# A two-group LSTM recurrence on one core: TensorE's order inside a step, with the output product and the filler round moved

## The chip, the cores and the metric

The kernel runs on 1 core of a Trainium2 chip. The metric is the device time in microseconds (us) of one execution; lower is better. It is written in Bass: each engine has its own instruction stream, executed in the written order, and the streams are tied together only by semaphores (`wait_ge`, `then_inc`). TensorE is PE in the profile (its weight loads PEld), VectorE is DVE, ScalarE is ACT, GpSimd is POOL and SyncE is SP.

## The reference, cut to what matters

128 images of 16 patches go through a patch embedding, a banded attention and a mixture of 8 LSTM experts of which each token takes 2. The part that the change touches is the experts' recurrence over the 128 images as a sequence:

```python
def step(carry, xt):
    h, c = carry
    gates = xt @ Wi + h @ Wh + b            # 128 -> 512, per expert
    i_, f_, g_, o_ = jnp.split(gates, 4, axis=-1)
    c = sigmoid(f_) * c + sigmoid(i_) * tanh(g_)
    h = sigmoid(o_) * tanh(c)
    return ((h, c), h @ Wo + bo)            # output product, per expert
...
y = jnp.einsum('ken,nk,keno->no', mask, rw, out)    # weighted by the router, summed over experts
```

Sequence length S is 128, a step has 16 tokens (PATCHES), H = 128, E = 8 experts, K = 2 choices.

## The kernel before

After embedding, attention and routing (the first 156 us of the span) comes the recurrence: 128 steps, each dependent on the last. The 8 experts are split into two groups g = 0 and 1 of four experts, and the two groups run half a step apart, so that one group's elementwise work lies beside the other's products. A group has 4 experts x 2 choices x 16 tokens = 128 rows of state.

The gates of group g at step s are a PSUM bank of 128 x 512. They are summed from six passes of TensorE. A pass is four matmuls, one for each expert, that run side by side in four column groups of the array (128 x 32 weights, 512 columns streamed). Three passes come from the input (`from_inputs`, L384: pass 0, 1 and 2 by its argument; they need only `xm_ready`, the masked input) and three from the hidden state (`from_hidden`, L397: two from its high half, `h16[..., 0, :]`, which need `h_ready`, and the last from the low half, which needs `low_ready`). The last one reports `gates_ready`.

From there the loop of one group goes: ACT takes tanh of three gates (L560, 128x384) and of the fourth (L560, 128x128); DVE forms the two products (L838, `products`) and the new cell (L845, `cell`); ACT takes tanh of the cell (L565); DVE forms the new hidden state in rows (L855, `state_row`, `row_ready`); TensorE turns it with a 128x128 f32 transpose (`turn`, L407) into PSUM; ACT copies the high half of it to f16 (L570, `state_high`, `h_ready`) and DVE the rest (L861, `state_low`, `low_ready`), and the hidden passes of the next step can run.

Off this loop, DVE weights the turned state by the router (L871) and makes the masked input two steps ahead (L882, `masked_input`); POOL sums the choices into `ring` (L957). When 8 steps are in the ring, `output(t, e)` (L427) multiplies the 128 tokens of body t by the output weights of expert e, one expert in each step, from step 9 on; it is one f32 matmul in the code and two pairs of weight load and matmul in the trace. When all 8 experts have been summed, DVE adds the result (L895, `add_output`) at the end of every eighth step, and SP stores the tile.

The order on DVE in step s is: row of group 0, L871 of group 1, products of group 1, low half of group 0, cell of group 1, masked input, row of group 1, products and cell of group 0, low half of group 1, L871 of group 0. On ACT it is: gates of group 0, high half of group 1 (of the step before), cell of group 0, three gates of group 1, high half of group 0, fourth gate of group 1, cell of group 1.

Everything is ordered by hand; no scheduler reorders it. TensorE's order in one step is the loop that the change edits, and a "filler" below means an input pass, which can run at any time once the masked input is there.

Of the kernel before, what the change touches and what calls it, by code (L numbers as in the profile page):

```python
# [13 lines left out]
IMAGES = 128  # L14
# [27 lines left out]
UNROLL = P // PATCHES  # L42
# [10 lines left out]
def vit_moe_lstm_kernel(nc, patches, tok_w, tok_b, qkv_w, proj_w, proj_b, router_w, router_b,  # L53
                        w_in, w_hid, gate_b, w_out, out_b, consts, out):
    with ExitStack() as ctx:
# [189 lines left out]
        def _(pe):  # L245
# [128 lines left out]
            def gates(g, par):  # L374
                return gate_bank[g][par]

            def from_inputs(g, s, par, passes=range(3)):

                pe.wait_ge(S["xm_ready"], s + 1)
                for n in passes:  # L380
                    part, w = ((0, IN_HI), (0, IN_LO), (1, IN_HI))[n]
                    for q in range(4):
                        e = 4 * g + q
                        pe.matmul(gates(g, par)[32 * q:32 * q + 32], xm[:, par, part, 32 * e:32 * e + 32],  # L384
                                  w16[:, e, w, :], start=n == 0, stop=False)

            def from_hidden(g, s, par, passes=range(3)):

                for n in passes:
                    part, w = ((0, HID_HI), (0, HID_LO), (1, HID_HI))[n]  # L390
                    if n == 0:
                        pe.wait_ge(pair["h_ready"][g], s + 1)
                    if n == 2:
                        pe.wait_ge(pair["low_ready"][g], s + 1)
                    for q in range(4):
                        e = 4 * g + q
                        m = pe.matmul(gates(g, par)[32 * q:32 * q + 32], h16[:, 1 - par, part, 32 * e:32 * e + 32],  # L397
                                      w16[:, e, w, :], start=False, stop=n == 2)
                if n == 2:
                    m.then_inc(pair["gates_ready"][g], 1)  # L400

            def turn(g, s):

                pe.wait_ge(pair["row_ready"][g], s + 1)
                if s > 0:
                    pe.wait_ge(pair["hc_done"][g], s)
                pe.transpose(turned[g][:, 0:P], h_row[:, g, :], ident).then_inc(pair["tr_ready"][g], 1)  # L407
# [9 lines left out]
            def output(t, e):  # L417

                half = t % 2
                if e % 4 == 0:  # L420
                    pe.wait_ge(pair["mixed"][e // 4], t * UNROLL + (UNROLL + 1))
                if e == 0:
                    if t < 2:
                        pe.wait_ge(S["bias_added"], NSUPER)
                    else:
                        pe.wait_ge(S["y_ready"], t - 1)
                m = pe.matmul(y_bank[half], ring[:, e, half * P:(half + 1) * P], wo[:, e, :],  # L427
                              start=e == 0, stop=e == EXPERTS - 1)
                if e == EXPERTS - 1:
                    m.then_inc(S["y_psum"], 1)  # L430

            from_inputs(0, 0, 0, (0,))
            for s in range(-1, IMAGES):
                if s > UNROLL:
                    t, e = (s - UNROLL - 1) // UNROLL, (s - UNROLL - 1) % UNROLL
                    output(t, e)
                if s == 0:
                    pe.wait_ge(S["bias_added"], 2)
                if s >= 0:
                    turn(0, s)  # L440
                par = (s + 1) % 2
                if s + 1 < IMAGES:
                    from_inputs(0, s + 1, par, (1, 2))
                    from_hidden(0, s + 1, par)
                    from_inputs(1, s + 1, par, (0,))
                if s + 2 < IMAGES:
                    from_inputs(0, s + 2, 1 - par, (0,))
                if s >= 0:
                    turn(1, s)
                if s + 1 < IMAGES:  # L450
                    from_inputs(1, s + 1, par, (1, 2))
                    from_hidden(1, s + 1, par)
            output(BODIES - 2, EXPERTS - 1)
            for e in range(EXPERTS):
                output(BODIES - 1, e)
# [563 lines left out]
```

## Time and profile before

| | us |
|---|---|
| median of 3 runs | 644.39 (643.88 to 646.03) |
| the profiled execution's own time | 642.09 |
| its span (first to last instruction) | 639.9 |
| PE busy | 589.0 (92%) |
| DVE busy | 492.7 (77%) |
| ACT busy | 377.0 (59%) |
| POOL busy | 110.4 (17%) |
| DMA, mean over the span | 65 GB/s |

Times in rows are counted from the span's start. A line number is that of the kernel. "x4" or "x12" is a number of instructions of one kind that the view has merged; the time shown is the start of the first and the whole length. The time in brackets is how long the engine had been idle, and what ended that. PE's ends are modelled by the profiler and include the pipeline's latency, so neighbouring matmuls overlap in it: starts are the safer thing to compare.

### The profile page before, as it was taken

How to read it: one execution, taken by the hardware profiler on the slowest of the kernel's cores; microseconds unless marked ns; L12 is line 12 of the kernel's file. 1: busy time of each engine (PE TensorE's matmuls, PEld its weight loads, DVE VectorE, ACT ScalarE, POOL GpSimd, SP SyncE). 2: the span in 40 equal slices, each digit the busy share in tenths (PEclk: the TensorE clock that was granted, in tenths of full speed). 3: DMA queues.
4: the chain of work that ended last, by engine and by line, in shares of the span. 5: the costliest groups of instructions: out<-in, count | busy, mean ns of one | idle time of the engine just before them, and what ended most of it. 6: DMA issues, size and time to landing. Idle time of an engine off the chain costs nothing.

```text
span 639.9 us, 19889 instructions
## 1 busy us (share of the span) xinstructions
PE 589.0 (92%) x7984; PEld 244.0 (38%) x7984; DVE 492.7 (77%) x1684; ACT 377.0 (59%) x1116; POOL 110.4 (17%) x288
## 2 busy tenths in 40 slices
PE   6967882868999999999999999999999999999997
PEld 2433541546223333333333333333333333333333
DVE  0576677775888888888888888888888888888885
ACT  1233763322566666666666666666666666666664
POOL 1380000000111111112112112112111111211211
PEclk9987787775999999999999999999999999999999
DMA  8950000003121221121212111222212121122120
GB/s 295 395 184 2 1 1 3 2 1 68 29 52 56 62 61 56 52 55 50 70 59 60 50 56 51 62 67 58 56 51 56 53 71 58 56 51 55 51 66 20
DMA packets 34251, 41.63 MB, mean 65 GB/s; under 512 B 7256, under 2 KB 19816, under 8 KB 34160
## 3 DMA queue, kind: packets, MB, share of 16 engines
q1 hardware_dynamic: 34160, 40.37, 20.6%
q8 instruction: 63, 1.03, 0.7%
q14 instruction: 28, 0.23, 0.1%
HBM read 39.12 MB, written 1.25 MB: 63 GB/s over the span
## 4 chain that ended last, share of the span: by engine, by line
PE 85%; DVE 8%; issue 3%; ACT 3%; DMA 1%; SPq 0%; POOL 0%; DVEq 0%
PE quad L384 30%; PE quad L397 26%; PE quad L427 8%; PE quad L407 7%; PE quad L268 4%; PE quad L341 1%; PE quad L334 1%; PE quad L369 1%; ACT w L488 1%; PE quad L310 1%; DVE mix L655 1%; DVE bn L679 1%; PE quad L350 1%; DMA work<-in_patches_dram 1%; ACT work L560 1%
## 5 line engine op out<-in xcount | busy, mean ns | idle before, releaser
L384 PE MATMUL quad<-w,xm 128*32 128x512 f16 x3072 | 241.2, 386 | 0.0
L397 PE MATMUL quad<-w,h 128*32 128x512 f16 x3072 | 218.8, 383 | 0.0
L560 ACT ACTIVATE work<-quad 128x384 f32<-128x384 f32 (+1 forms) x512 | 182.0, 382 | 58.8 <-PE quad L397 55.4
L957 POOL TENSOR_TENSOR mix<-hc 128x64 f32<-128x64 f32 x256 | 88.8, 347 | 471.7 <-DVE hc L871 458.9
L838 DVE SCALAR_TENSOR_TENSOR work<-work 128x256 f32<-128x256 f32 x256 | 109.4, 427 | 77.8 <-ACT work L560 77.7
L565 ACT ACTIVATE work<-work 128x128 f32<-128x128 f32 x256 | 79.7, 311 | 95.8 <-DVE work L845 95.8
L397 PEld LDWEIGHTS quad<-w,h 128*32 128x32 f16 x3072 | 57.6, 94 | 159.6 <-ACT h L570 80.5
L384 PEld LDWEIGHTS quad<-w,xm 128*32 128x32 f16 x3072 | 57.9, 95 | 81.4 <-DVE xm L882 44.2
L407 PE MATMUL quad<-cst,work 128*128 128x128 f32 x256 | 77.4, 302 | 3.2 <-DVE work L855 2.9
L855 DVE SCALAR_TENSOR_TENSOR work<-work 128x128 f32<-128x128 f32 x256 | 74.6, 292 | 6.5 <-ACT work L565 1.1
L570 ACT ACTIVATE h<-quad 128x128 f16<-128x128 f32 x254 | 70.3, 277 | 11.3 <-PE quad L407 0.8
L845 DVE SCALAR_TENSOR_TENSOR work<-work 128x128 f32<-128x128 f32 x256 | 73.3, 286 | 4.4
L871 DVE TENSOR_TENSOR hc<-quad,work 128x128 f32<-128x128 f32 x256 | 72.3, 283 | 0.3 <-issue 0.3
L861 DVE TENSOR_TENSOR h<-quad,h 128x128 f16<-128x128 f32 x254 | 72.0, 283 | 0.4 <-ACT h L570 0.4
L427 PE MATMUL quad<-wo,mix 128*128 128x128 f32 x256 | 60.5, 323 | 0.0
L882 DVE TENSOR_TENSOR xm<-xT,work 127x512 f16<-127x512 f16 x128 | 53.4, 418 | 0.0
L407 PEld LDWEIGHTS quad<-cst,work 128*128 128x128 f32 x256 | 35.9, 140 | 36.1 <-DVE work L855 35.7
L427 PEld LDWEIGHTS quad<-wo,mix 128*128 128x128 f32 x256 | 37.6, 188 | 27.3 <-issue 27.1
L275 PE MATMUL quad<-tokw 128*128 128x512 f32 x48 | 25.8, 683 | 10.2 <-ACT work L515 10.2
L268 PE MATMUL quad<-work,tokw 128*128 128x512 f32 x24 | 14.1, 746 | 6.3 <-DMA work<-in_patches_dram 6.3
L679 DVE BATCH_NORM_STATS2 bn<-quad 128x6 f32<-128x128 f32 x16 | 3.5, 286 | 20.0 <-PE quad L252 20.0
L275 PEld LDWEIGHTS quad<-tokw 128*128 128x128 f32 x48 | 10.5, 234 | 20.8 <-issue 20.8
(137 smaller groups left out, 326.0 us busy)
## 6 DMA issues: line engine op xcount, KB each, us to landing
work<-scr_c SPq DMA_DIRECT2D x64, 256.0 KB, 3.2
work<-scr_m SPq DMA_DIRECT2D x64, 128.0 KB, 3.3
work<-in_patches_dram SPq DMA_DIRECT2D x4, 768.0 KB, 9.9
mix<-in_patches_dram SPq DMA_DIRECT2D x4, 768.0 KB, 11.0
w<-in_w_in_dram SPq DMA_DIRECT2D x1, 2048.0 KB, 13.4
mix<-in_w_in_dram SPq DMA_DIRECT2D x1, 2048.0 KB, 18.4
w<-in_w_hid_dram SPq DMA_DIRECT2D x1, 2048.0 KB, 19.2
out_dram<-h SPq DMA_DIRECT2D x16, 64.0 KB, 2.9
```

The costliest lines, as they stand in the source:

```text
L384: pe.matmul(gates(g, par)[32 * q:32 * q + 32], xm[:, par, part, 32 * e:32 * e + 32], w16[:, e, w, :], start=n == 0, stop=False)
L397: m = pe.matmul(gates(g, par)[32 * q:32 * q + 32], h16[:, 1 - par, part, 32 * e:32 * e + 32], w16[:, e, w, :], start=False, stop=n == 2)
L407: pe.transpose(turned[g][:, 0:P], h_row[:, g, :], ident).then_inc(pair["tr_ready"][g], 1)
L427: m = pe.matmul(y_bank[half], ring[:, e, half * P:(half + 1) * P], wo[:, e, :], start=e == 0, stop=e == EXPERTS - 1)
L560: act.activation(gt[:, g, gates], gate_bank[g][par][:, gates], ACT.Tanh, scale=unscaled).then_inc(pair[ready][g], 1)
L565: act.activation(thc[:, g, :], gt[:, g, 4 * P:5 * P], ACT.Tanh, scale=0.5).then_inc(pair["thc_ready"][g], 1)
L838: dve.scalar_tensor_tensor(out=prod[:, g, :].rearrange("p (a u) -> p a u", u=P), in0=gt[:, g, 0:2 * P].rearrange("p (a u) -> p a u", u=P), ...
L845: dve.scalar_tensor_tensor(out=gt[:, g, 4 * P:5 * P], in0=prod[:, g, P:], scalar=0.5, in1=prod[:, g, 0:P], op0=ALU.mult, op1=ALU.add).then ...
L855: dve.scalar_tensor_tensor(out=h_row[:, g, :], in0=gt[:, g, 3 * P:4 * P], scalar=1.0, in1=thc[:, g, :], op0=ALU.add, op1=ALU.mult).then_in ...
L861: dve.tensor_tensor(h16[:, s % 2, 1, cols(g)], turned[g][:, 0:P], h16[:, s % 2, 0, cols(g)], ALU.subtract).then_inc(pair["low_ready"][g], 1)
L871: dve.tensor_tensor(hc[:, cols(g)], turned[g][:, 0:P], cst_s[:, half, in_half * SEQ + g * HALF:in_half * SEQ + (g + 1) * HALF], ALU.mult). ...
L957: pool.tensor_tensor(ring[:, 4 * g:4 * g + 4, at:at + PATCHES], by_choice[:, :, 0, :], by_choice[:, :, 1, :], ALU.add).then_inc(pair["mixe ...
```

## The change

Only TensorE's instruction stream is edited, and only the order within a step. All instructions stay, none is added, and no wait is added or taken away; each wait goes along with the instruction that it guards.

- `output(t, e)` goes from the head of the step, in front of `turn(0, s)`, to just behind `turn(1, s)`.
- Input pass 1 of group 1 goes from behind `turn(1, s)` to in front of it.
- Input pass 0 of group 0 for step s + 2 (the filler round) goes from in front of `turn(1, s)` to the end of the step, behind group 1's hidden passes.

```diff
             for s in range(-1, IMAGES):
-                if s > UNROLL:
-                    t, e = (s - UNROLL - 1) // UNROLL, (s - UNROLL - 1) % UNROLL
-                    output(t, e)
+                par = (s + 1) % 2
                 if s == 0:
                     pe.wait_ge(S["bias_added"], 2)
                 if s >= 0:
                     turn(0, s)
-                par = (s + 1) % 2
                 if s + 1 < IMAGES:
                     from_inputs(0, s + 1, par, (1, 2))
                     from_hidden(0, s + 1, par)
-                    from_inputs(1, s + 1, par, (0,))
+                    from_inputs(1, s + 1, par, (0, 1))
+                if s >= 0:
+                    turn(1, s)
+                if s > UNROLL:
+                    t, e = (s - UNROLL - 1) // UNROLL, (s - UNROLL - 1) % UNROLL
+                    output(t, e)
+                if s + 1 < IMAGES:
+                    from_inputs(1, s + 1, par, (2,))
+                    from_hidden(1, s + 1, par)
                 if s + 2 < IMAGES:
                     from_inputs(0, s + 2, 1 - par, (0,))
-                if s >= 0:
-                    turn(1, s)
-                if s + 1 < IMAGES:
-                    from_inputs(1, s + 1, par, (1, 2))
-                    from_hidden(1, s + 1, par)
             output(BODIES - 2, EXPERTS - 1)
```

## Rows read from the trace of the kernel before

**Rows 1.** The page's chain that ended last, shares by engine.

```profile
PE 85%; DVE 8%; issue 3%; ACT 3%; DMA 1%; SPq 0%; POOL 0%; DVEq 0%
```

**Rows 2.** The turns' weight loads in 108 steps with an output product: count, durations, first and last start.

```profile
L407 PEld LDWEIGHTS quad<-cst,work x217: 137/139/144, 206.6 to 607.1; 128*128 128x128 f32 x109
```

**Rows 3.** Timeline, group 0's turn in two steps, four steps apart, without an output product.

```profile
177.15 0.14 PEld L407 LDWEIGHTS quad<-cst,work 128*128 128x128 f32 x1 [0.36 <-DVE work L855]
...
191.74 0.14 PEld L407 LDWEIGHTS quad<-cst,work 128*128 128x128 f32 x1 [0.36 <-DVE work L855]
```

**Rows 4.** Timeline of one step with an output product, what belongs to group 0.

```profile
391.47 0.10 PEld L397 LDWEIGHTS quad<-w,h 128*32 128x32 f16 x4 [0.36 <-DVE h L861]
391.59 0.29 DVE L855 SCALAR_TENSOR_TENSOR work<-work 128x128 f32<-128x128 f32 x1
...
391.80 0.30 PEld L427 LDWEIGHTS quad<-wo,mix 128*128 128x128 f32 x2 [0.23 <-issue]
...
392.01 0.14 PEld L407 LDWEIGHTS quad<-cst,work 128*128 128x128 f32 x1
...
392.12 0.27 PE L407 MATMUL quad<-cst,work 128*128 128x128 f32 x1
...
392.32 0.62 PE L384 MATMUL quad<-w,xm 128*32 128x512 f16 x8
392.43 0.28 ACT L570 ACTIVATE h<-quad 128x128 f16<-128x128 f32 x1
...
392.77 0.83 PE L397 MATMUL quad<-w,h 128*32 128x512 f16 x12
...
393.65 0.66 ACT L560 ACTIVATE work<-quad 128x384 f32<-128x384 f32 x2
...
394.63 0.29 DVE L845 SCALAR_TENSOR_TENSOR work<-work 128x128 f32<-128x128 f32 x1
...
394.84 0.28 DVE L861 TENSOR_TENSOR h<-quad,h 128x128 f16<-128x128 f32 x1
...
395.72 0.14 PEld L407 LDWEIGHTS quad<-cst,work 128*128 128x128 f32 x1
```

**Rows 5.** Timeline of the same step, what belongs to group 1.

```profile
391.92 0.49 ACT L560 ACTIVATE work<-quad 128x384 f32<-128x384 f32 x1 [0.36 <-PE quad L397]
...
392.44 0.43 DVE L838 SCALAR_TENSOR_TENSOR work<-work 128x256 f32<-128x256 f32 x1 [0.36 <-ACT work L560]
...
392.78 0.28 DVE L861 TENSOR_TENSOR h<-quad,h 128x128 f16<-128x128 f32 x1
392.99 0.28 DVE L845 SCALAR_TENSOR_TENSOR work<-work 128x128 f32<-128x128 f32 x1
...
393.66 0.10 PEld L384 LDWEIGHTS quad<-w,xm 128*32 128x32 f16 x4 [0.34 <-DVE xm L882]
393.99 0.14 PEld L407 LDWEIGHTS quad<-cst,work 128*128 128x128 f32 x1 [0.23 <-DVE work L855]
...
394.25 0.61 PE L384 MATMUL quad<-w,xm 128*32 128x512 f16 x8
394.36 0.28 ACT L570 ACTIVATE h<-quad 128x128 f16<-128x128 f32 x1
...
394.70 0.88 PE L397 MATMUL quad<-w,h 128*32 128x512 f16 x12
```

**Rows 6.** Timeline of the end, where output products follow group 1's last turn.

```profile
635.00 0.14 PEld L407 LDWEIGHTS quad<-cst,work 128*128 128x128 f32 x1 [1.76 <-DVE work L855]
...
635.17 2.49 PE L427 MATMUL quad<-wo,mix 128*128 128x128 f32 x18
...
635.61 1.86 PEld L427 LDWEIGHTS quad<-wo,mix 128*128 128x128 f32 x16 [0.24 <-POOL mix L957]
```

**Rows 7.** Timeline, DVE in a step that adds a finished output tile.

```profile
402.65 0.28 DVE L895 TENSOR_TENSOR h<-quad,h 128x128 f32<-128x128 f32 x1
402.85 0.28 DVE L855 SCALAR_TENSOR_TENSOR work<-work 128x128 f32<-128x128 f32 x1
```

## The prediction

> **What bounds the kernel now.** The page's chain of what ended last gives PE 85% [rows 1]. Read alone, that says: TensorE is full, reordering it can't help. The timeline says otherwise. In a step TensorE starts 12 passes, two turns and one output product. Two passes take 0.45 us (the eight matmuls from 394.25, then the next at 394.70 [rows 5]), so 12 take 2.7; a turn is some 0.2 to 0.26, the output product 0.22. That is about 3.4 of a step of 3.71, and the turns show it: group 1's is released by DVE's row, after 0.23 us of idle weight loading [rows 5]. So I read the step as loops of latency, with TensorE's order deciding who is late.
>
> The length of a step comes from the turns' weight loads: 108 steps in 607.1 - 206.6 = 400.5 us, 3.708 each [rows 2]. The first steps of the recurrence have no output product (it starts at step 9), and there four steps take 191.74 - 177.15 = 14.59, 3.648 each [rows 3]. This is the experiment that the kernel makes for us: deleting the output product outright, in the old order, is worth 0.06 us a step. Steps 9 to 127 have one, 119 of them, so 7.1 us is the most that hiding it can give unless the loops themselves get shorter.
>
> Two loops have to be followed. I write T0 and T1 for the weight loads of the two turns, h for the start of group 0's third hidden pass and L for that of group 1's.
>
> *Group 1 alone.* T1 to its hidden passes: 393.99 to 394.70, 0.71. Two passes to L: 0.44. L to its tanh: 391.47 to 391.92, 0.45. Tanh to its next turn: 391.92 to 393.99, 2.07 (on the way L838, L861 of the other group and L845 start one behind the other on DVE) [rows 4, 5]. Sum 3.67. It really takes 3.71, so this loop has 0.04 of slack: L should come at 394.70 + 0.44 = 395.14, and comes one step after 391.47, at 395.18, because the low half of group 1 (DVE, 394.84) stood behind group 0's cell (394.63) [rows 4].
>
> *Group 0, through group 1's low half.* T0 to the copy 0.42 (392.01 to 392.43), copy to hidden passes 0.34 (392.77), two passes to h 0.44 (393.21), h to L 1.97 (395.18), L to T0 0.54 (395.72). Sum 3.71 [rows 4]: this one binds.
>
> In it sits the output product. Group 0's row ends at 391.59 + 0.29 = 391.88; a released load starts some 0.06 later (L861 ends at 395.12, the load of L stands at 395.18), so the turn could start at 391.94. It starts at 392.01, and its matmul at 392.12, behind the output's second one. Then the copy starts 0.42 after T0, where group 1's, with nothing in front, starts 0.37 after T1 (393.99 to 394.36) [rows 4, 5]. So 0.07 + 0.05 = 0.12 of the loop is the output product's.
>
> **The change part by part.** No instruction and no wait is added or lost.
>
> *Output product out of the head of the step.* Loop 0 loses the 0.05 between T0 and the copy for certain: T0 to h becomes 0.71 + 0.44 = 1.15, as for group 1. The 0.07 it would lose too, if nothing else stood there.
>
> *The filler round takes that place.* It is one pass behind L: it starts at L + 0.22. What is the earliest load of 128-column weights behind a pass of 32-column matmuls? The output product shows it: its load has no wait in this step, yet starts at 391.80, 0.33 after the pass at 391.47, with 0.23 idle put down to nothing ("issue") [rows 4]. So T0 comes at L + 0.22 + 0.33 = L + 0.55, no earlier than now (0.54). Released by its row alone it would come at L + 0.47. Loop 0 after: 1.15 + 1.97 + 0.55 = 3.67.
>
> The Trainium skill, "TensorEngine Tiling (Array Packing)", section Key Properties, has the rule that changing the tiling mode, not just the tile, drains the engine. That agrees with the 0.33 against 0.22 between two passes. It speaks against this edit, since a switch is set directly before the turn. Without such a drain loop 0 would be 3.59, the step would still be set by group 1's loop, and the time would be 0.4 us lower than the sum below; the count of switches per step, four, stays.
>
> *Filler's own wait.* In its old place it waited for the masked input (0.34 idle, DVE L882 [rows 5]). At its new place (L + 0.22, 395.40) that input is 1.7 us old: no wait. It was hidden anyway, in front of a turn that DVE released.
>
> *Pass 1 of group 1 in front of its turn.* TensorE then has from h: pass 0, pass 1, switch: T1 no earlier than T0 + 1.15 + 0.22 + 0.22 + 0.33 = 1.92. Group 1's tanh stands 0.10 before T0 (L + 0.45 against L + 0.55), its turn 2.07 later, at T0 + 1.97. Hidden, by 0.05. Without that cover it would delay the turn one for one.
>
> *Output product behind group 1's turn.* It must fit beside ACT's copy, for the hidden passes start 0.71 after T1 by h_ready. The end of the trace has the same neighbours: load of the turn 635.00, first output matmul 635.17, so 0.17; outputs follow each other by 0.11 (16 loads in 1.86) [rows 6]; from the last matmul of a 128-column product to a pass 0.20 (392.12 to 392.32 [rows 4]); then the one remaining input pass, 0.23. Sum 0.17 + 0.11 + 0.20 + 0.23 = 0.71. It just fits: 0 by this, and the old content of the window (0.26 + 0.45) was 0.71 too. The switch from an output product to a pass isn't in the trace. Bounds: 0.20 from the turn, 0.33 from the switch the other way. I take 0.20, as both are 128x128 f32 matmuls followed by the same pass. A gain is excluded, since h_ready stays at 0.71.
>
> *Those who wait for it.* Each eighth output product reports y_psum. DVE's add at the end of that step comes behind L871, some 0.2 after 394.84, that is T0 + 3.0; the product is done by about T1 + 0.6, T0 + 2.6. POOL's wait for it stands behind the same L871. Neither is late. The product's inputs in the ring are a step and more old.
>
> *Steps that add a tile.* L895 takes 0.20 of DVE in front of group 0's row [rows 7]: the row starts three times 0.20 after the low half instead of 0.46 (394.84 to 391.59 + 3.71), 0.14 late. T0 has 0.08 of room (L + 0.55 against L + 0.47); 0.06 remains, and as both loops are now equally long it may not be made up. 14 such steps: 0 to 0.8 us, I take 0.4. Before, the same lateness merely took the place of the output product's.
>
> *Sum.* Both loops come to 3.67; read to the third digit by the 3.648 of [rows 3], which is group 1's loop without an output product, plus one or two hundredths of lateness, 3.665. Gain 3.708 - 3.665 = 0.043, times 119 = 5.1, less 0.4: 4.7 us. Steps without an output product, the 156 us ahead of the recurrence and the end (it waits for POOL at 635.61 [rows 6]) stay. The profiled execution took 642.09 for a span of 639.9, so its span would be 635.2 and its time 637.4; the median of the runs is 2.3 above the profiled one, and I forecast on the median: 644.39 - 4.7 = 639.7.
>
> **The rivals.** *Group 0's turn stays as late as it was (no change).* T0 isn't earlier against L even in my sum; all of the gain is the 0.05 between T0 and the copy. If a load behind a drain is exposed like the output product's, the copy comes 0.42 after T0 and loop 0 is 3.72. For: behind its own switch the output product took 0.32 from its load to the turn's matmul (391.80 to 392.12 [rows 4]), 0.10 more than its two matmuls at 0.11 [rows 6]. Against: group 1's turn follows a filler pass by just 0.33 today (393.66 to 393.99) and its copy comes 0.37 later [rows 5]. Time 644.4, with 643 to 646 for halves of it.
>
> *The output product delays group 1's hidden passes (slower).* If its switch back to passes costs 0.33, the passes start 0.13 later, group 1's loop is 3.80, 0.09 over today: 119 x 0.09 = 10.7, 655. It decides from 0.04 on (3.67 + 0.04 = 3.71). For: the window has no slack at all. Against: a turn, equal in shape, switches in 0.20.
>
> *The full 0.06 (faster still).* If everything fits without a hundredth of loss, the step is 3.648: 7.1 us, 637.3. This is the lower end of the forecast.
>
> **How the numbers follow.** Likeliest case, a step of 3.65 to 3.68: 0.77, its own range 637.2 to 641.5. Group 0's turn as late as before: 0.14. Group 1 delayed: 0.09. A change under 0.3%, 1.9 us, can't be told from none. So faster 0.77, same 0.14, slower 0.09. The range reaches over the no-change case and leaves out the slow one: 637.2 to 644.7.
>
> **What would show it.** Right: the turns' loads 3.66 to 3.67 apart; the copy (L570) 0.37 after both turns' loads; L427 0.17 behind group 1's turn, its pass 0.48 behind it; T0 0.33 behind the filler pass with an idle "issue" before it. Wrong: group 1's hidden passes more than 0.75 after T1, waiting for no ACT copy; or T0 later than L + 0.58; or steps of 3.73 and more where a tile is added, not made up after.

## The result, and the profile after

| | before | changed |
|---|---|---|
| median of 20 runs, us | 643.74 | 636.77 |
| ratio, 95% interval | | 0.9919 (0.9895 to 0.9944) |
| profiled execution's span, us | 639.9 | 634.3 |

The medians are over all 20 runs, the ratio leaves out disturbed ones of either kernel, and so isn't the quotient of the two. The kernel became faster by 0.8%, 643.74 x 0.0081 = 5.2 us; 4.7 were forecast. By the ratio, the 644.39 that the forecast started from becomes 639.2, for 639.7 forecast. The changed kernel's own median, 636.77, lies 0.4 us under the lower end of the stated range (637.2); single runs of either kernel scatter over 10 us and more (635.68 to 649.50 before, 631.53 to 641.34 changed), so the medians can't carry a reading of half a microsecond. The step itself can be read far more sharply than that. The turns' weight loads in the same 108 steps (columns as in [rows 2]):

```profile
L407 PEld LDWEIGHTS quad<-cst,work x217: 137/138/142, 204.3 to 600.2; 128*128 128x128 f32 x109
```

395.9 / 108 = 3.666 us a step, where it was 3.708 [rows 2]. This mean has 13 steps in it that add a finished tile; the forecast of 3.665 was for a step that adds none, with the tiles' loss taken off separately. Four such steps in a row, by group 0's turn in the timeline:

```profile
409.57 0.14 PEld L407 LDWEIGHTS quad<-cst,work 128*128 128x128 f32 x1 [0.42 <-DVE work L855]
...
424.20 0.14 PEld L407 LDWEIGHTS quad<-cst,work 128*128 128x128 f32 x1 [0.42 <-DVE work L855]
```

14.63 / 4 = 3.658 each. The timeline of one step, first what belongs to group 0, as [rows 4]:

```profile
387.02 0.10 PEld L397 LDWEIGHTS quad<-w,h 128*32 128x32 f16 x4 [0.31 <-DVE h L861]
...
387.25 0.39 PE L384 MATMUL quad<-w,xm 128*32 128x512 f16 x4
...
387.57 0.14 PEld L407 LDWEIGHTS quad<-cst,work 128*128 128x128 f32 x1 [0.42 <-DVE work L855]
...
387.94 0.28 ACT L570 ACTIVATE h<-quad 128x128 f16<-128x128 f32 x1
...
388.26 0.12 PEld L397 LDWEIGHTS quad<-w,h 128*32 128x32 f16 x8 [0.32 <-ACT h L570]
388.27 0.82 PE L397 MATMUL quad<-w,h 128*32 128x512 f16 x12
...
390.68 0.10 PEld L397 LDWEIGHTS quad<-w,h 128*32 128x32 f16 x4 [0.32 <-DVE h L861]
...
390.91 0.39 PE L384 MATMUL quad<-w,xm 128*32 128x512 f16 x4
...
391.23 0.14 PEld L407 LDWEIGHTS quad<-cst,work 128*128 128x128 f32 x1 [0.42 <-DVE work L855]
```

What to see: the filler (387.25) stands where the output product stood, and the turn's load comes 0.32 behind it, 0.55 behind group 1's third hidden pass (387.02). That is no earlier than before (0.54 [rows 4]). The copy comes 0.37 after the load, where it took 0.42. Group 0's loop: 0.37 + 0.33 + 0.44 to h at 388.71, 1.97 to 390.68, 0.55 to 391.23: 3.66. The bracket of the turn names DVE's row, but that row ended at 387.43 (next fence); 0.06 later the load could have gone, and it went 0.08 after that. The bracket names who was last by semaphore, and here TensorE itself was later.

The same timeline, what belongs to group 1, as [rows 5], with the row of group 0:

```profile
387.14 0.29 DVE L855 SCALAR_TENSOR_TENSOR work<-work 128x128 f32<-128x128 f32 x1
...
387.48 0.49 ACT L560 ACTIVATE work<-quad 128x384 f32<-128x384 f32 x1 [0.37 <-PE quad L397]
...
389.55 0.14 PEld L407 LDWEIGHTS quad<-cst,work 128*128 128x128 f32 x1 [0.52 <-DVE work L855]
...
389.72 0.39 PE L427 MATMUL quad<-wo,mix 128*128 128x128 f32 x2
389.92 0.28 ACT L570 ACTIVATE h<-quad 128x128 f16<-128x128 f32 x1
390.03 0.10 PEld L384 LDWEIGHTS quad<-w,xm 128*32 128x32 f16 x4
...
390.24 0.12 PEld L397 LDWEIGHTS quad<-w,h 128*32 128x32 f16 x8
390.26 0.82 PE L397 MATMUL quad<-w,h 128*32 128x512 f16 x12
...
391.13 0.49 ACT L560 ACTIVATE work<-quad 128x384 f32<-128x384 f32 x1 [0.36 <-PE quad L397]
```

Behind the turn (389.55): output product at 0.17, input pass at 0.48, hidden passes at 0.71, and the copy at 0.37. The load of these hidden passes (390.24) has no idle time in front of it, where group 0's (388.26, fence above) has 0.32 until ACT's copy: the weights of the input pass were loaded just before, at 390.03, and the two are level. The window is full and costs next to nothing.

A step that adds a finished tile:

```profile
398.06 0.28 DVE L895 TENSOR_TENSOR h<-quad,h 128x128 f32<-128x128 f32 x1
...
398.26 0.28 DVE L855 SCALAR_TENSOR_TENSOR work<-work 128x128 f32<-128x128 f32 x1
...
398.59 0.14 PEld L407 LDWEIGHTS quad<-cst,work 128*128 128x128 f32 x1 [0.47 <-DVE work L855]
```

The trace has this group's turn before at 394.89: 3.70. In the old order such a step was longer too (3.75 to 3.76), but the next one was 3.66 and made it up; now the 13 steps are some 0.05 longer (one of them 0.08) and none behind them is shorter, 0.6 us in all.

The span fell by 5.6 and the recurrence doesn't account for all of it. From group 0's turn of step 9 to that of step 127 it was 195.48 to 633.10 = 437.6, and is now:

```profile
193.34 0.14 PEld L407 LDWEIGHTS quad<-cst,work 128*128 128x128 f32 x1 [0.42 <-DVE work L855]
...
625.75 0.14 PEld L407 LDWEIGHTS quad<-cst,work 128*128 128x128 f32 x1 [0.36 <-DVE work L855]
```

432.4, so 5.2 less. What stood ahead was 2.1 shorter (195.48 to 193.34), and the end from there 1.7 longer (6.8 to 8.5). The former isn't the change's: in the 13 traces of this document the recurrence's first turn comes between 156.9 and 162.6, with 159.5 and 160.3 for the same changed kernel. The stretches view of the end (length, busy time and instructions of each engine, granted clock of TensorE, DMA) of the kernel before, and of the changed one:

```profile
633.10:639.90 6.80, 2.99 (x22) 2.37 (x21) 2.06 (x8) 0.88 (x3) 1.01 (x4) 1.00 0.07 19
```

```profile
625.70:634.30 8.60, 4.61 (x22) 4.11 (x22) 2.28 (x8) 0.97 (x3) 1.14 (x4) 0.80 0.05 15
```

The clock (1.00 is the upper level, 2.4 GHz) was at its lower level, 1.2 GHz, for part of the end. Whether that belongs to the change was tested below.

### The profile page after: what moved, and what is told of

The parts are those of the page before. It is cut to its first block, busy times and chain, and to the rows that moved or that the text cites. A ratio compares the mean times of both kernels' runs of the same rounds, so it can differ in the third digit from the quotient of the medians.

```text
span 634.3 us, 19889 instructions
## 1 busy us (share of the span) xinstructions
PE 581.1 (92%) x7984; PEld 239.2 (38%) x7984; DVE 493.4 (78%) x1684; ACT 372.5 (59%) x1116; POOL 111.6 (18%) x288
## 4 chain that ended last, share of the span: by engine, by line
PE 86%; DVE 6%; issue 4%; ACT 2%; DMA 2%; SPq 0%; DVEq 0%
PE quad L384 30%; PE quad L397 26%; PE quad L407 12%; PE quad L427 5%; PE quad L268 4%; PE quad L275 2%; PE quad L341 1%; PE quad L334 1%; PE quad L310 1%; ACT w L488 1%; DVE bn L679 1%; DMA work<-in_patches_dram 1%; PE quad L350 1%; PE quad L294 1%; PE quad L297 1%
## 5 line engine op out<-in xcount | busy, mean ns | idle before, releaser
L384 PE MATMUL quad<-w,xm 128*32 128x512 f16 x3072 | 257.4, 384 | 0.5 <-DVE xm L882 0.5
L397 PE MATMUL quad<-w,h 128*32 128x512 f16 x3072 | 212.3, 381 | 0.3
L407 PE MATMUL quad<-cst,work 128*128 128x128 f32 x256 | 84.1, 328 | 5.7 <-DVE work L855 3.0
L384 PEld LDWEIGHTS quad<-w,xm 128*32 128x32 f16 x3072 | 69.6, 95 | 46.3 <-issue 1.6
L427 PE MATMUL quad<-wo,mix 128*128 128x128 f32 x256 | 49.9, 285 | 0.0
L427 PEld LDWEIGHTS quad<-wo,mix 128*128 128x128 f32 x256 | 45.3, 222 | 0.0
```

## The experiments

All edits are small. "Changed" is the kernel after; the time of a step is read from each kernel's own trace, over the same 108 steps (12 to 120), and is good to about 0.001. Each ratio is to runs of the kernel before on the same chip, whose medians were 641.64 to 643.38.

| label | edit | step, us | median, us | ratio to before (95%) |
|---|---|---|---|---|
| (before) | | 3.708 | 643.74 | |
| (changed) | | 3.666 | 636.77 | 0.9919 |
| u1_output_first | changed, output back at the head | 3.925 | 667.39 | 1.0392 (1.0322 to 1.0462) |
| u2_pass1_behind | changed, pass 1 back behind turn 1 | 3.872 | 661.22 | 1.0321 (1.0241 to 1.0401) |
| u3_filler_before | changed, filler back before turn 1 | 3.765 | 648.62 | 1.0106 (1.0040 to 1.0172) |
| s1_output_alone | before, output moved alone | 3.869 | 661.44 | 1.0321 (1.0241 to 1.0402) |
| s2_pass1_alone | before, pass 1 moved alone | 3.831 | 654.90 | 1.0219 (1.0094 to 1.0345) |
| s3_filler_alone | before, filler moved alone | 3.924 | 664.76 | 1.0373 (1.0264 to 1.0483) |
| d2_output_twice | changed, output product issued twice | 3.881 | 663.24 | 1.0332 (1.0264 to 1.0399) |
| n0_two_of_eight | changed, 6 of 8 output products left out | 3.664 | 636.95 | 0.9917 (0.9866 to 0.9969) |
| f0_no_filler | changed, filler left out | 3.658 | 637.55 | 0.9889 (0.9791 to 0.9988) |
| a0_changed_again | changed, unedited | 3.663 | 635.18 | 0.9885 (0.9779 to 0.9990) |
| m1_tile_add_later | changed, tile's addition moved on DVE | 3.658 | 636.97 | 0.9878 (0.9788 to 0.9969) |

**Undo one move of the three.**

```diff
+                if s > UNROLL:
+                    t, e = (s - UNROLL - 1) // UNROLL, (s - UNROLL - 1) % UNROLL
+                    output(t, e)
                 par = (s + 1) % 2
...
-                if s > UNROLL:
-                    t, e = (s - UNROLL - 1) // UNROLL, (s - UNROLL - 1) % UNROLL
-                    output(t, e)
```

> The changed order, with the output product alone put back at the head of the step. Theory (two latency loops, TensorE's order decides who is late): from group 1's third hidden pass, filler pass 0.22, switch 0.33, two output matmuls 0.21, so the turn's load at L + 0.76 instead of L + 0.55, and the copy 0.42 behind it instead of 0.37. Loop 0 is 0.42 + 0.34 + 0.44 + 1.97 + 0.76 = 3.93 a step, 0.22 over the kernel before: 644 + 26 = 670 us. Rival (the three moves are independent of one another, and the gain is a sum of theirs): the filler and pass 1 moved, which cost nothing, the output product as before: a step of 3.71, 644 us.

```diff
-                    from_inputs(1, s + 1, par, (0, 1))
+                    from_inputs(1, s + 1, par, (0,))
...
-                    from_inputs(1, s + 1, par, (2,))
+                    from_inputs(1, s + 1, par, (1, 2))
```

> The changed order, with input pass 1 of group 1 alone put back behind its turn. Theory: the window between the turn and the hidden passes then holds 0.17 + 0.11 + 0.20 + 0.23 + 0.22 = 0.93 us against 0.71 for the copy, so group 1's loop becomes 3.67 + 0.22 = 3.89 a step, 0.18 over the kernel before: 644 + 21 = 665 us. Rival (the gain is the output product leaving the head, and what stands around group 1's turn has slack): a step of 3.67, 638 us.

```diff
                     from_inputs(1, s + 1, par, (0, 1))
+                if s + 2 < IMAGES:
+                    from_inputs(0, s + 2, 1 - par, (0,))
                 if s >= 0:
                     turn(1, s)
...
-                if s + 2 < IMAGES:
-                    from_inputs(0, s + 2, 1 - par, (0,))
```

> The changed order, with the filler round alone put back in front of group 1's turn. Theory: group 0's turn is no longer held by the filler's switch, but TensorE has three passes and a switch between h and group 1's turn, 0.66 + 0.33 = 0.99; a loop over TensorE: tanh of group 1 to h 1.20 (through group 0's low half on DVE), 0.99 to the turn, 0.71 + 0.44 to L, 0.45 to the tanh: 3.79 a step, 0.08 over the kernel before, 644 + 10 = 654 us. Rival (the filler in front of the turn was hidden, as in the kernel before, and its new place only costs, by the switch in front of group 0's turn): a step of 3.65 to 3.67, 636 to 638 us.

Measured: 667, 661 and 649 us, against 670, 665 and 654 by the theory and 644, 638 and 637 by the rivals. All three rivals fall. The change took 0.042 off a step; undoing one of its moves adds 0.099 to 0.259, so each undo ends above the kernel before. The timeline of u1 at the head of a step shows the terms one by one:

```profile
402.38 0.10 PEld L397 LDWEIGHTS quad<-w,h 128*32 128x32 f16 x4 [0.40 <-DVE h L861]
...
402.61 0.39 PE L384 MATMUL quad<-w,xm 128*32 128x512 f16 x4
...
402.93 0.30 PEld L427 LDWEIGHTS quad<-wo,mix 128*128 128x128 f32 x2 [0.42 <-issue]
...
403.14 0.14 PEld L407 LDWEIGHTS quad<-cst,work 128*128 128x128 f32 x1
...
403.56 0.28 ACT L570 ACTIVATE h<-quad 128x128 f16<-128x128 f32 x1 [0.24 <-PE quad L407]
```

402.38 to 403.14 is 0.76, as forecast, and the copy is 0.42 behind the load. The timeline of u2 behind group 1's turn:

```profile
402.00 0.14 PEld L407 LDWEIGHTS quad<-cst,work 128*128 128x128 f32 x1 [0.72 <-DVE work L855]
...
402.17 0.39 PE L427 MATMUL quad<-wo,mix 128*128 128x128 f32 x2
...
402.37 0.28 ACT L570 ACTIVATE h<-quad 128x128 f16<-128x128 f32 x1
...
402.49 0.61 PE L384 MATMUL quad<-w,xm 128*32 128x512 f16 x8
...
402.93 0.82 PE L397 MATMUL quad<-w,h 128*32 128x512 f16 x12
```

The copy is there at 0.37, the hidden passes start at 0.93 instead of 0.71: TensorE is what they wait for.

u3 is the one whose size was least sure: 3.765 for 3.79. Its timeline in front of group 1's turn:

```profile
403.91 0.82 PE L384 MATMUL quad<-w,xm 128*32 128x512 f16 x12
...
404.65 0.14 PEld L407 LDWEIGHTS quad<-cst,work 128*128 128x128 f32 x1 [0.34 <-DVE work L855]
```

The three passes and the switch take 0.74 from the first of them, 0.96 with the pass before (0.22), where 0.99 was summed from rounded terms. DVE is named in the bracket again, though three passes stood in the way: over the steps of this trace the load stands 0.46 behind the start of DVE's row, where in the changed kernel it stands 0.35 behind.

**One move alone, from the kernel before.** The edits are the same three, each applied to the old order.

```diff
-                if s > UNROLL:
-                    t, e = (s - UNROLL - 1) // UNROLL, (s - UNROLL - 1) % UNROLL
-                    output(t, e)
...
                 if s >= 0:
                     turn(1, s)
+                if s > UNROLL:
+                    t, e = (s - UNROLL - 1) // UNROLL, (s - UNROLL - 1) % UNROLL
+                    output(t, e)
```

> The kernel before with only the output product moved, from the head of the step to behind group 1's turn; filler and pass 1 as before. Theory: the window behind the turn holds the product and two passes, 0.93 us against 0.71, group 1's loop is 3.87 to 3.89 a step, 119 x 0.17 = 20 us slower than before: 664 us. Rival (the output product leaving the head is the gain, the other two moves are by-work): 637 to 640 us.

```diff
-                    from_inputs(1, s + 1, par, (0,))
+                    from_inputs(1, s + 1, par, (0, 1))
...
-                    from_inputs(1, s + 1, par, (1, 2))
+                    from_inputs(1, s + 1, par, (2,))
```

> The kernel before with only pass 1 of group 1 moved in front of its turn, where the filler still stands; output product at the head. Theory: a loop over TensorE: L to T0 0.54, T0 to h 1.20, three passes and the switch to T1 0.99, T1 to L 1.15: 3.88 a step, 20 us slower than before: 664 us. Rival (TensorE has slack in front of group 1's turn, since the turn waits for DVE): 644 us.

```diff
-                if s + 2 < IMAGES:
-                    from_inputs(0, s + 2, 1 - par, (0,))
...
                     from_hidden(1, s + 1, par)
+                if s + 2 < IMAGES:
+                    from_inputs(0, s + 2, 1 - par, (0,))
```

> The kernel before with only the filler round moved to the end of the step, in front of the output product. Theory: L to T0 is 0.76 (filler 0.22, switch 0.33, two output matmuls 0.21), loop 0 is 0.42 + 0.34 + 0.44 + 1.97 + 0.76 = 3.93 a step, 26 us slower than before: 670 us. Rival (the filler is hidden wherever it stands): 644 us.

Measured: 661, 655 and 665 us (steps of 3.869, 3.831 and 3.924) against 664, 664 and 670. Every move by itself makes the kernel 2 to 4% slower, and of the orders tried only the three together make it faster. Each ratio here rests on two runs, and that of s2 reaches down to 1.0094; the steps, 0.12 to 0.22 longer than the 3.708 before, are clear. s2 missed by 0.05 a step: in its trace the loop over TensorE is 0.53 + 1.19 + 0.97 + 1.14 = 3.83, while I had added 0.54, 1.20, 0.99 and 1.15. Four terms, each 0.01 to 0.02 too high, were added up as if exact.

**The window behind group 1's turn: double its content, or take it away.** In d2 the products inside the loop are issued twice into the same sum; in n0 experts 1 to 6 are left out there.

```diff
+                if twice:
+                    pe.matmul(y_bank[half], ring[:, e, half * P:(half + 1) * P], wo[:, e, :],
+                              start=e == 0, stop=False)
...
-                    output(t, e)
+                    output(t, e, True)
```

> The changed order, with each output product inside the loop of steps issued twice into the same sum (so the result holds those products doubled). Theory: the window behind group 1's turn is exactly full, so two more matmuls of 0.11 make group 1's loop 3.67 + 0.22 = 3.89 a step: 119 x 0.22 = 26 us over the changed kernel, 663 us. Rival (TensorE has idle time there, put down as idle weight loading): up to 0.2 us a step is free, 637 to 641 us.

```diff
-                    output(t, e)
+                    if e in (0, 7):
+                        output(t, e)
```

> The changed order, with six of the eight experts' output products left out inside the loop of steps (experts 1 to 6; the result lacks them). Theory: in its new place the product is hidden beside ACT's copy, so steps with and without one are both 3.66 long, and the time is that of the changed kernel, 637 us, within 1. Rival (the output product still costs part of its 0.22 us in the new place): steps without one are shorter by 0.05 to 0.22, 632 down to 617 us.

663.2 us for the doubled (663 expected), 637.0 for the thinned (637 expected). Two more matmuls cost 0.215 a step, their full price; removing six of eight products gives nothing that can be told, 3.664 where the unedited kernel has 3.666 and, a second time, 3.663. Of d2's trace:

```profile
402.60 0.14 PEld L407 LDWEIGHTS quad<-cst,work 128*128 128x128 f32 x1 [0.51 <-DVE work L858]
...
402.77 0.39 PE L428 MATMUL quad<-wo,mix 128*128 128x128 f32 x2
402.99 0.39 PE L430 MATMUL quad<-wo,mix 128*128 128x128 f32 x2
403.31 0.40 PE L384 MATMUL quad<-w,xm 128*32 128x512 f16 x4
403.54 0.82 PE L397 MATMUL quad<-w,h 128*32 128x512 f16 x12
```

The hidden passes start 0.94 after the turn's load. And of n0's, in a step without a product:

```profile
384.24 0.14 PEld L407 LDWEIGHTS quad<-cst,work 128*128 128x128 f32 x1 [0.52 <-DVE work L856]
...
384.50 0.40 PE L384 MATMUL quad<-w,xm 128*32 128x512 f16 x4
384.60 0.28 ACT L571 ACTIVATE h<-quad 128x128 f16<-128x128 f32 x1
...
384.93 0.12 PEld L397 LDWEIGHTS quad<-w,h 128*32 128x32 f16 x8 [0.34 <-ACT h L571]
```

Here they start 0.69 to 0.70 after the load and wait for ACT's copy; with a product it is 0.71, and nothing is waited for. So the product overflows the window by about 0.01. In n0 that gains nothing: the third hidden pass then comes 0.44 behind the first instead of 0.43, as it waits for the low half of the state, which on DVE stands behind group 0's cell.

**Which of the two loops holds the changed kernel.** In f0 input pass 0 of group 0 is left out of its gates, so nothing stands between group 1's hidden passes and group 0's turn.

```diff
-                if s + 2 < IMAGES:
-                    from_inputs(0, s + 2, 1 - par, (0,))
```

(The same pass ahead of the loop goes too, and pass 1 of group 0 opens the sum in its place.)

> The changed order, with input pass 0 of group 0 left out altogether (the gates of group 0 lack the product of the input with the high half of its weights), so that no pass stands in front of group 0's turn. Theory: the turn is then released by its row, at L + 0.47, loop 0 is 3.59 and has slack, but group 1's loop still takes 3.65 to 3.67: the step stays at 3.66. Only the 0.05 that each tile step loses is made up in the step behind it: 0.6 us less, 636. Rival (the switch behind the filler in front of the turn is what holds the changed kernel): steps of 3.59, 628 us.

637.6 us, against 636 by the theory and 628 by the rival. The step is 3.658 and doesn't fall to 3.59: the rival falls. Removing a whole pass from TensorE, and the switch in front of the turn with it, gives less than 0.01 a step, so group 1's loop by itself keeps the step near 3.65. But the little that it gives lies elsewhere than expected. The timeline of f0, again four steps that add no tile:

```profile
412.35 0.14 PEld L407 LDWEIGHTS quad<-cst,work 128*128 128x128 f32 x1 [0.36 <-DVE work L852]
...
426.95 0.14 PEld L407 LDWEIGHTS quad<-cst,work 128*128 128x128 f32 x1 [0.36 <-DVE work L852]
```

14.60 / 4 = 3.650, and 3.651 on average over all such steps from the third behind a tile on, where the changed kernel has 3.659 (3.656 in its second trace, 3.657 in m1). So f0 gives the length of group 1's loop, and n0, with group 1's window relieved, that of group 0's: its steps that neither add a tile nor follow one are 3.657. By these two runs group 0's loop, with the filler and its switch, is the longer one in the changed kernel, and group 1's stands some 0.006 behind it. The four steps of [rows 3], which have no output product, say it too. They take 3.656 to 3.659 each in the eight traces whose filler stands in front of group 0's turn (s3 among them, where nothing else was moved), and 3.645 to 3.647 in before, s1 and f0, where it doesn't. So there the filler's new place costs 0.01 a step.

The making-up behind a tile step, which f0 was expected to show, hardly came. The turns at 397.70, 401.48, 405.06 and 408.70 are 3.78, 3.58 and 3.64 apart, 11.00 in sum, where three ordinary steps take 10.95; the changed kernel has 3.70, 3.66 and 3.66, 11.02 for 10.98. A tile costs 0.04 to 0.05 in both, and what f0 gains it gains in the ordinary steps.

**The tile's addition, and the end.**

```diff
                 state_row(1, s)
+                if s % UNROLL == 1 and s > 2 * UNROLL:
+                    add_output(s // UNROLL - 2)
...
-                if s % UNROLL == 0 and s >= 2 * UNROLL:
-                    add_output(s // UNROLL - 2)
```

> The changed order, with DVE's addition of a finished tile moved from the end of every eighth step, in front of group 0's row, to the next step behind group 1's row, where DVE has 0.27 us between two instructions and needs 0.20. Theory: the 13 steps of 3.71 become 3.66 like all others, 0.6 us less than the changed kernel, which only the profile can tell: 636 us. Rival (group 1's part has no room for it): products of group 0 come up to 0.2 later, 13 steps lengthen by that, 2.6 us more, 639 us.

> The changed kernel itself, unedited, beside the three others on the same chip. Both theories: 637 us, 0.992 of the kernel before; steps of 3.66 to 3.67. In its earlier trace the end of the kernel ran at a granted clock of 0.5 and took 1.8 us longer than before; if that belongs to the new order it is there again, if it is chance the end takes 6.8 us as in the kernel before.

The view of m1's DVE in its tile step, and its turns in 108 steps:

```profile
401.79 0.29 DVE L855 SCALAR_TENSOR_TENSOR work<-work 128x128 f32<-128x128 f32 x1
402.00 0.28 DVE L895 TENSOR_TENSOR h<-quad,h 128x128 f32<-128x128 f32 x1
402.26 0.43 DVE L838 SCALAR_TENSOR_TENSOR work<-work 128x256 f32<-128x256 f32 x1
```

```profile
L407 PEld LDWEIGHTS quad<-cst,work x217: 137/138/141, 206.3 to 601.4; 128*128 128x128 f32 x109
```

The addition fits between the row and the products (0.47 apart with it as without), the tile steps are 3.66 like the others, and 108 steps take 395.1 instead of 395.9. That is 0.8 less, for 0.6 expected; against the second trace of the unedited kernel (395.6) it is 0.5. The medians (636.97 and 635.18 for the unedited one, intervals about 0.01 wide either way) can't show it. By its profile m1 is the better order; by its time it is equal.

a0's end, in the stretches view:

```profile
626.20:633.20 7.00, 2.98 (x22) 2.58 (x22) 2.27 (x8) 0.97 (x3) 1.12 (x4) 1.00 0.06 19
```

The same kernel, full clock, 7.0 us. So the new order doesn't bring the slow end every time. Whether it makes it likelier is open: five of the nine traces with the output product behind group 1's turn have it, and none of the four with the product at the head (before, u1, s2, s3), which are too few to decide.

## Why the prediction was right

*Group 0's loop* was predicted as 1.15 + 1.97 + 0.55 = 3.67 and reads 1.14 + 1.97 + 0.55 = 3.66. The gain came from where the sum had it: not from an earlier turn, but from the 0.05 between its load and the copy, once the load had no other weights in front of it.

*Group 1's loop* was predicted at 3.67 too, with no slack. f0 shows it: with group 0's loop relieved, 3.65 is left. So "both loops are equally long" was right to the hundredth; the longer of the two is group 0's, by some 0.006. The prediction's aside that without the switch behind the filler the step "would still be set by group 1's loop" is borne out by the same run, though its 3.65 is 0.006 less than with the filler.

*The output product behind the turn* was priced by the end of the trace, 0.17, 0.11 and 0.20, with the switch back to passes not seen. It is 0.17 to the first matmul and 0.48 to the pass, as summed. The slow rival rested on the switch costing 0.33; the 0.48 excludes it, and u2 and d2 show that it would have decided: 0.22 more in that window made the mean step 0.21 longer in both.

*The switch in front of group 0's turn* is 0.32 behind the filler (0.33). The sign asked for an idle "issue" before the load; the bracket names DVE's row instead, though the load stands 0.08 later than that row allowed. The exposure that the no-change rival feared isn't there: the copy is 0.37 behind the load.

*Pass 1 in front of group 1's turn* was called hidden by 0.05. Tanh to turn is 2.07 as before, so it was; with one more pass there, as in u3, it is 2.18.

*The tile steps*: 0 to 0.8 us not made up, 0.4 taken. It was 0.6 for the 13 such steps of the 108 (14 in the whole recurrence), since they kept some 0.05 of the 0.06 at stake. m1 removes it.

*TensorE's own work* was read a little high. The 0.45 from 394.25 to 394.70 [rows 5], taken for two passes, ends with the wait for ACT's copy (394.36, and 0.34 more); two passes one behind the other start 0.43 to 0.44 apart, so 12 take 2.6, not 2.7. Nothing hangs on it.

*The sum*: 4.7 us forecast, 5.2 measured, both by the ratio and by the recurrence's own 437.6 to 432.4. The sum had two errors against each other. An ordinary step became 3.658, not 3.665: "one or two hundredths of lateness" over the 3.648 of [rows 3] was one, and 119 steps gain 5.9 instead of 5.1. The 14 tile steps then took 0.7 instead of 0.4. That the mean step came to 3.666, nearly the figure forecast for a step without a tile, is a coincidence of the two. The sizes are below what the run times can tell: the interval of the ratio is 3.6 to 6.8 us, and it holds either gain. The forecast of 639.7 was made on a median of three, 644.39; on the later one of twenty the kernel before is 643.74.

## What to carry to other kernels

An engine 92% busy isn't thereby the bound: write down the loops of a recurrence with the start-to-start time of every link, and see which link names a wait. Fixed work belongs in a window that a wait keeps open anyway, and its price there is the window's overflow, not its length; here the window behind group 1's turn was full to the hundredth (0.71 us), and the places before the two turns nearly so (0.55 for the filler and its switch, 0.05 of room for pass 1), which is why three moves together gain 0.04 a step and any one alone loses 0.12 to 0.22. A run that relieves one of two nearly equal loops shows the length of the other, not which of them held: relieve each in turn (f0 and n0) and compare steps of one kind. Steps of the trace that happen to lack the work in question are the cheapest experiment of all.

## What the runs showed of the hardware that wasn't expected

- TensorE's granted clock went to its lower level in the last 7 us of 5 of the 13 traces (changed, u3, d2, f0, m1), for 3.4 us each; in the other eight it stayed at the upper one. Before group 1's last turn TensorE had idled 1.65 to 1.79 us in those five, 1.65 to 1.79 in four that kept the upper level (a0, n0, u2, s1) and 1.52 in the other four (before, u1, s2, s3). Output matmuls that start 0.11 apart at 2.4 GHz are then 0.21 apart, and in the changed kernel the end took 8.5 us instead of 6.8.
- The switch between 32-column and 128-column matmuls costs about the same both ways in these traces: 0.32 to 0.33 from the start of a 32-column pass to the next 128-column load (0.22 between two passes, so 0.1 more), and 0.20 from a 128-column matmul to a pass, against 0.11 between two of its kind, 0.09 more.
- An output product is two matmuls. Their starts are 0.21 apart in the four kernels where it comes directly behind a 32-column pass (before, u1, s2, s3) and 0.11 apart where it comes behind a turn. So the place behind another 128-column instruction saves the product 0.1 of its own time besides the switch.
